# The bf16 high halves written by ScalarE instead of VectorE, in an eight-core attention and FFN layer

## The chip, the cores and the metric

The kernel runs on one Trainium2 chip, on 8 of its NeuronCores. All cores run the same program on their own share of the heads and rows; they exchange nothing. The metric is the device time in microseconds (us) of the slowest core. Engines are named as the profile names them: PE is TensorE's matmul and PEld its weight load, DVE is VectorE, ACT is ScalarE, POOL is GpSimd, SP is SyncE, which here only issues DMAs. A letter q behind a name (DVEq, SPq) is that engine's instruction queue.

## What is computed

The reference is one transformer layer in fp32, cut here to what the work consists of. B is 2, the sequence S is 4096, the width D is 2048, there are 16 heads of 128, and the FFN is 5632 wide.

```python
q, k, v = x @ wq.T, x @ wk.T, x @ wv.T         # 16 heads of 128
a1 = softmax(q1 @ k1.T * scale)                # q1, q2: the two halves of a head
a2 = softmax(q2 @ k2.T * scale)
out = (a1 - lam * a2) @ v                      # differential attention
normed = out / sqrt(mean(out*out) + eps) * 0.2
x = layernorm(x + t(normed) @ wo.T)
h = sigmoid(x @ Q(w1).T) * (x @ Q(w2).T)       # Q(w): ternary -1, 0, 1
x = layernorm(x + h @ Q(w3).T)                 # threshold from mean(abs(w))
```

To keep fp32-like accuracy on a bf16 matmul array, each fp32 operand a is held as two bf16 tiles: hi = bf16(a), and lo = bf16(a - hi). A product is then three matmuls (hi by hi, hi by lo, lo by hi), or two where the other operand is ternary and exact in bf16.

## The kernel before

The kernel is written out by hand. A small class, `Sched` (L30), collects operations in program order. For each it works out, from the names of what it reads and writes, on which other engine's count it has to wait; each engine then runs its own list in the order in which the program added to it. Two rules of `Sched.emit` matter here. A read or write behind an unfinished operation of the same engine puts a drain in front (L116). And a VectorE or ScalarE operation that reads PSUM first waits for the last PSUM read that the other of the two has been given (L110 to L115), so the two never read PSUM at the same time. `sch.fence()` makes every engine wait for all the others.

Each core works through four units u (two batches by two of its heads), and then the FFN. The pieces that the change or the prediction touches:

- **Weight splits**, three for each u (L409 to L414): one 128x2048 piece of wq, wk or wv is loaded by SP into the single buffer WRAW, and `split` (L332) makes its hi (L334) and lo (L336) tiles. The next load waits for the lo.
- **QKV steps**, 128 for each u (L417 to L435; 8 chunks sc4 of 512 columns, by 16 blocks dc). SP loads a 128x512 tile of x into one of two buffers XT4, `split` makes XPH4 and XPL4 (two buffers each), and nine 128x512 matmuls use them. The load of step i needs the split of step i-2 to be done, and the hi of step i needs the matmuls of step i-2 to be done. `qkv_step_load(i)` stands ahead of `qkv_step_mms(i-1)` in program order.
- **QKV tail**, one for each chunk, 32 in all (`qkv_tail`, L437): six passes of 128x512 out of PSUM, hi of q, k and v (L439, L441, L444) and then lo (L446, L449, L452), all on VectorE. Then ScalarE squares q, a selector matmul sums it, VectorE takes the maximum (L461), and the same for k. The matmuls of the next chunk stand behind this in TensorE's list.
- **Attention**: for each of 8 chunks qc of 512 queries, 32 rounds of `scores_exp` and `usums` (L527 to L574). At the end of a chunk come four rounds (t4) of a chain on VectorE (L606 to L628), two one-column ACTIVATEs for the rms (L630, L633), a scaling (L635), and `split` of a 128x128 tile into NH and NL. Behind that `gamma_step(5)` sums the absolute values of five pieces of the FFN weights; there are 132 pieces, so 27 of the 32 chunks have some and 5 have none.
- **Output projection** ("Wo" below), two row tiles for each u, eight steps jc for each (L646 to L679), 64 steps in all. SP loads 128x4096 fp32 (2 MB) of wo into the single buffer WOTRAW, `split` makes WOH and WOL, and 48 matmuls of 256 columns follow. The next load waits for the lo. After the layernorm of the tile, 16 TensorE transposes into one PSUM bank are each split out of PSUM into XLNH and XLNL (L703 to L708).
- **FFN, part A**, 176 steps hc (L759 to L783): SP loads w1 into F1RAW and POOL loads w2 into F2RAW (one buffer each), VectorE makes the ternary tiles (L764, L767, L774, L777), and for the step before, ScalarE takes a sigmoid (L752), VectorE multiplies (L754) and `split` makes a 128x256 tile of HIH and HIL. In VectorE's list the four ternary operations of step hc stand ahead of L754 and the split of step hc-1.
- **FFN, part B** (L790 to L829) has no split.

Of the kernel before, what the change touches and what calls it, by code (L numbers as in the profile page):

```python
# [7 lines left out]
AF = mybir.ActivationFunctionType  # L8
# [143 lines left out]
def build_nc(dbg=False, stop_u=4, do_ffn=True, stop_qc=None, stop_kt=None,  # L152
# [173 lines left out]
    def vop(fn, reads, writes):  # L326
        add("vector", fn, reads=reads, writes=writes)
# [2 lines left out]
        add("scalar", fn, reads=reads, writes=writes)  # L330

    def split(hi, lo, src, rkeys, hikey, lokey, scale=None):  # L332
        if scale is None:
            vop((lambda h, s: (lambda e: e.tensor_copy(h, s)))(hi, src),  # L334
                tuple(rkeys) + (hikey,), (hikey,))
            vop((lambda l, s, h: (lambda e: e.scalar_tensor_tensor(  # L336
                l, s, 1.0, h, op0=OP.mult, op1=OP.subtract)))(lo, src, hi),
                tuple(rkeys) + (hikey, lokey), (lokey,))
        else:
            vop((lambda h, s: (lambda e: e.tensor_scalar(  # L340
                h, s, scale, None, op0=OP.mult)))(hi, src),
                tuple(rkeys) + (hikey,), (hikey,))
            vop((lambda l, s, h: (lambda e: e.scalar_tensor_tensor(
                l, s, scale, h, op0=OP.mult, op1=OP.subtract)))(lo, src, hi),
                tuple(rkeys) + (hikey, lokey), (lokey,))

    def dump(nm, src_ap, keys):
        if dbg:
# [55 lines left out]
    for u in range(stop_u):  # L404
# [31 lines left out]

        def qkv_tail(sc4):  # L437
            qsl = slice(sc4 * 512, (sc4 + 1) * 512)
            vop((lambda d_: (lambda e: e.tensor_copy(d_, pb(0, 512))))(  # L439
                QH[:, qsl]), ("pb0", "qh"), ("qh",))  # L440
            vop((lambda d_: (lambda e: e.tensor_scalar(  # L441
                d_, pb(1, 512), CSCALE, None, op0=OP.mult)))(KH[:, qsl]),
                ("pb1", "kh"), ("kh",))
            vop((lambda d_: (lambda e: e.tensor_copy(d_, pb(2, 512))))(  # L444
                VH[:, qsl]), ("pb2", "vh"), ("vh",))
            vop((lambda l_, h_: (lambda e: e.scalar_tensor_tensor(  # L446
                l_, pb(0, 512), 1.0, h_, op0=OP.mult, op1=OP.subtract)))(
                QL[:, qsl], QH[:, qsl]), ("pb0", "qh", "ql"), ("ql",))
            vop((lambda l_, h_: (lambda e: e.scalar_tensor_tensor(  # L449
                l_, pb(1, 512), CSCALE, h_, op0=OP.mult, op1=OP.subtract)))(  # L450
                KL[:, qsl], KH[:, qsl]), ("pb1", "kh", "kl"), ("kl",))
            vop((lambda l_, h_: (lambda e: e.scalar_tensor_tensor(  # L452
                l_, pb(2, 512), 1.0, h_, op0=OP.mult, op1=OP.subtract)))(
                VL[:, qsl], VH[:, qsl]), ("pb2", "vh", "vl"), ("vl",))
            for col, pk in [(0, "pb0"), (1, "pb1")]:
                sc_ = 1.0 if col == 0 else CSCALE
                add("scalar", (lambda p_, s_: (lambda e: e.activation(
                    SQS4, p_, AF.Square, scale=s_)))(pb(col, 512), sc_),
                    reads=(pk, "sqs4"), writes=("sqs4",))
                mm(pb(3, 512), HSEL, SQS4, True, True, ("hsel", "sqs4"), ("pb3",))  # L460
                vop(lambda e: e.tensor_reduce(NXC, pb(3, 512, 0, 2), axis=AX.X,  # L461
                                              op=OP.max), ("pb3", "nxc"), ("nxc",))
                vop((lambda cl: (lambda e: e.tensor_tensor(
                    NX[0:2, cl:cl + 1], NX[0:2, cl:cl + 1], NXC, op=OP.max)))(col),
                    ("nxc", "nx"), ("nx",))
# [457 lines left out]
```

How the kernel before makes its waits and increments, by code:

```python
                    def body(e):  # L141
                        for it in streams[eng_name]:
                            if it[0] == "drain":
                                e.drain()
                            elif it[0] == "wait":
                                e.wait_ge(it[1], it[2])
                            else:
                                it[1](e).then_inc(it[2], it[3])
```

## Time and profile before

| what | us |
|---|---|
| median of the 2 timed runs | 12304.42 |
| lowest and highest of them | 12223.72, 12385.12 |
| the profiled execution | 12191.35 |
| its span, from the first to the last instruction of the slowest core (core 2) | 12189.8 |
| spans of the other cores | 12001.0 to 12186.6 |
| busy in the span: PE, DVE, ACT, POOL | 7822.4, 6665.0, 1490.4, 329.4 |

The profile is of one execution, and it was 113 us faster than the median of the timed runs, which themselves lie 161 us apart. Between its own time and its span lie 1.6 us. Busy time is summed over the whole span, though the stages have different limits: the four units u take about 8.1 ms and the FFN 4.1 ms. A DVE row with a small idle time behind another DVE row may begin before the one ahead has ended, because the records of neighbours overlap by up to 0.1 us. Line numbers are those of the kernel before; in the changed kernel all lines behind `split` lie 6 lower, and the hi half of `split` is L333 there.

### The profile page before, as it was taken

What the parts mean: (1) busy time and instruction counts of PE and PEld (TensorE: products, weight loads), DVE (VectorE), ACT (ScalarE), POOL (GpSimd) and SP (SyncE); (2) the same over time, 40 slices, a digit from 0 to 9 for tenths busy, and PEclk for the clock granted to TensorE, in tenths of its full rate; (3) what the DMA queues carried; (4) which work ended last, traced back from release to release, by engine and by line L of the source; (5) the groups of instructions that cost most, each with busy time, mean ns of one, the idle gap of its engine ahead of it and who ended that gap; (6) DMA issues with size and microseconds to landing.
All of it is one profiled execution on the core that took longest, in us unless ns stands there. A gap on an engine that the chain in (4) does not pass through costs nothing.

```text
span 12189.8 us, 127157 instructions; the slowest of 8 cores (12001.0 to 12189.8 us)
## 1 busy us (share of the span) xinstructions
PE 7822.4 (64%) x42140; PEld 4080.3 (33%) x42140; DVE 6665.0 (55%) x9880; ACT 1490.4 (12%) x2599; POOL 329.4 (3%) x316
## 2 busy tenths in 40 slices
PE   7776654876665376666547779547546655755764
PEld 3222222322222232222223223235435544534543
DVE  4555554445555455565544666556547636635654
ACT  0122220012222001222100233100000000000000
POOL 0000000000000000000000000000000000000000
PEclk8777776778777687888778889778778877877877
DMA  3111113311111331111232000146436535634643
GB/s 90 40 32 35 35 46 103 94 33 33 35 35 53 100 98 40 35 35 31 77 98 82 21 21 1 59 124 173 127 98 183 152 107 149 173 103 125 173 127 97
DMA packets 516587, 998.40 MB, mean 82 GB/s; under 512 B 20849, under 2 KB 177010, under 8 KB 514930
## 3 DMA queue, kind: packets, MB, share of 16 engines
q1 hardware_dynamic: 440306, 696.65, 20.1%
q0 software_dynamic: 75648, 293.62, 8.4%
q8 instruction: 359, 5.88, 0.2%
q14 instruction: 274, 2.24, 0.1%
HBM read 981.80 MB, written 8.39 MB: 81 GB/s over the span
## 4 chain that ended last, share of the span: by engine, by line
PE 39%; DMA 30%; DVE 18%; DVEq 8%; issue 4%; ACT 1%; ACTq 0%; SPq 0%; POOL 0%; POOLq 0%
PE ps L321 38%; DMA arena<-w2b 12%; DMA arena<-w3b 11%; DVEq L144 7%; DMA arena<-woT 5%; DVE arena L336 3%; DMA arena<-w1b 2%; DVE arena L334 2%; DVE arena L397 2%; DVE arena L823 2%; DVE arena L820 2%; DVE arena L774 2%; PE ps L322 1%; DMA arena<-xT 0%; DVE arena L618 0%
## 5 line engine op out<-in xcount | busy, mean ns | idle before, releaser
L321 PE MATMUL ps<-arena 128*128 128x256 bf16 (+3 forms) x41112 | 7539.1, 365 | 3230.4 <-DVE arena L547 882.8
L321 PEld LDWEIGHTS ps<-arena 128*128 128x128 bf16 (+2 forms) x41112 | 3944.4, 108 | 6802.8 <-issue 5209.9
L334 DVE CAST arena<-arena 128x512 bf16<-128x512 f32 (+4 forms) x892 | 461.2, 517 | 1173.0 <-DMA arena<-woT 567.3
L541 ACT ACTIVATE arena<-ps,arena 128x512 f32<-128x512 f32 x1024 | 703.7, 687 | 3018.6 <-PE ps L321 2036.9
L322 PE MATMUL ps<-arena 128*128 128x128 f32 (+3 forms) x1028 | 301.0, 332 | 1109.8 <-DVE arena L806 426.7
L547 DVE CAST arena<-arena 128x512 bf16<-128x512 f32 x1024 | 437.8, 428 | 825.1 <-PE ps L321 794.8
L336 DVE SCALAR_TENSOR_TENSOR arena<-arena 128x512 bf16<-128x512 f32 (+4 forms) x892 | 777.7, 872 | 87.6 <-issue 5.4
L551 DVE SCALAR_TENSOR_TENSOR arena<-arena 128x512 bf16<-128x512 f32 x1024 | 709.3, 693 | 97.7 <-issue 3.6
L820 DVE TENSOR_SCALAR arena<-arena 128x2816 bf16<-128x2816 f32 x128 | 215.8, 1686 | 952.1 <-DMA arena<-w3b 952.1
L555 DVE SCALAR_TENSOR_TENSOR arena<-arena 128x512 bf16<-128x512 f32 x1024 | 700.9, 684 | 0.0
L544 ACT ACTIVATE arena<-ps,arena 128x512 f32<-128x512 f32 x1024 | 697.1, 681 | 0.0
L397 DVE TENSOR_REDUCE arena<-arena 128x1 f32<-128x2048 f32 x132 | 301.5, 2284 | 659.0 <-DMA arena<-w1b 220.5
L322 PEld LDWEIGHTS ps<-arena 128*128 128x128 f32 (+3 forms) x1028 | 144.9, 162 | 1279.3 <-issue 1276.5
L549 DVE CAST arena<-arena 128x512 bf16<-128x512 f32 x1024 | 437.0, 427 | 156.1 <-ACT arena L544 87.6
L774 DVE TENSOR_SCALAR arena<-arena 128x2048 bf16<-128x2048 f32 x176 | 226.3, 1286 | 512.1 <-DMA arena<-w2b 512.1
L777 DVE SCALAR_TENSOR_TENSOR arena<-arena 128x2048 bf16<-128x2048 f32 x176 | 413.9, 2352 | 16.3
L767 DVE SCALAR_TENSOR_TENSOR arena<-arena 128x2048 bf16<-128x2048 f32 x176 | 413.9, 2352 | 16.3
L823 DVE SCALAR_TENSOR_TENSOR arena<-arena 128x2816 bf16<-128x2816 f32 x128 | 403.4, 3152 | 16.8 <-issue 10.5
L764 DVE TENSOR_SCALAR arena<-arena 128x2048 bf16<-128x2048 f32 x176 | 274.2, 1558 | 75.7 <-DMA arena<-w1b 75.5
L752 ACT ACTIVATE arena<-ps 128x256 f32<-128x256 f32 x176 | 67.6, 384 | 1999.9 <-PE ps L321 1973.5
L316 POOL DMA_DIRECT2D arena<-w2b x176 | 203.8, 1158 | 1948.6 <-DVE arena L754 1528.9
L316 POOL DMA_DIRECT2D arena<-xresg x64 | 34.5, 540 | 8030.9 <-DVE arena L400 5357.5
(83 smaller groups left out, 1267.9 us busy)
## 6 DMA issues: line engine op xcount, KB each, us to landing
arena<-w2b POOLq DMA_DIRECT2D x176, 1024.0 KB, 7.6
arena<-xT SPq DMA_DIRECT2D x512, 256.0 KB, 2.8
arena<-woT SPq DMA_DIRECT2D x64, 2048.0 KB, 8.6
arena<-w3b POOLq DMA_DIRECT2D x64, 1408.0 KB, 8.7
arena<-xresg POOLq DMA_DIRECT2D x64, 128.0 KB, 5.8
outp<-arena POOLq DMA_DIRECT2D x8, 1024.0 KB, 4.3
arena<-wqT SPq DMA_DIRECT2D x4, 1024.0 KB, 5.7
arena<-wkT SPq DMA_DIRECT2D x4, 1024.0 KB, 5.7
```

Source lines behind the costliest of these rows:

```text
L144: e.drain()
L321: (lambda d, l, r, s1, s2, t: (lambda e: e.matmul(d, l, r, start=s1, stop=s2) if not t else e.matmul(d, l, r, is_transpose=True)))(dst, lh ...
L322: d, l, r, start=s1, stop=s2) if not t else e.matmul(
L334: vop((lambda h, s: (lambda e: e.tensor_copy(h, s)))(hi, src), tuple(rkeys) + (hikey,), (hikey,))
L336: vop((lambda l, s, h: (lambda e: e.scalar_tensor_tensor(l, s, 1.0, h, op0=OP.mult, op1=OP.subtract)))(lo, src, hi), tuple(rkeys) + (hikey ...
L397: vop(lambda e: e.tensor_reduce(GCOL, YT, axis=AX.X, op=OP.add, apply_absolute_value=True), ("yt", "gcol"), ("gcol",))
L541: sop((lambda S_: (lambda e: e.activation(E1R, S_, AF.Exp, bias=M12[:, 0:1])))(S1), (k1, "m12", "e1r"), ("e1r",))
L544: sop((lambda S_: (lambda e: e.activation(E2R, S_, AF.Exp, bias=M12[:, 1:2])))(S2), (k2, "m12", "e2r"), ("e2r",))
L551: vop((lambda l_, h_: (lambda e: e.scalar_tensor_tensor(l_, E1R, 1.0, h_, op0=OP.mult, op1=OP.subtract)))(EL1[bs], EH1[bs]), ("e1r", f"eh1 ...
L555: vop((lambda l_, h_: (lambda e: e.scalar_tensor_tensor(l_, E2R, 1.0, h_, op0=OP.mult, op1=OP.subtract)))(EL2[bs], EH2[bs]), ("e2r", f"eh2 ...
L774: vop(lambda e: e.tensor_scalar(T2B2, F2RAW, -1.0, THV[1][:, 0:1], op0=OP.mult, op1=OP.is_gt), ("fw2", "th1", "t2b2"), ("t2b2",))
L823: vop((lambda p_: (lambda e: e.scalar_tensor_tensor(Q3H[p_], F3RAW, THV[2][:, 0:1], T3B, op0=OP.is_gt, op1=OP.subtract)))(par), ("fw3", "t ...
```

## The change

Every hi half that `split` made on VectorE is now made by ScalarE, as an ACTIVATE with the function Copy and the scale as a constant. The lo half stays on VectorE. The same is done to the three hi passes of `qkv_tail`. The hi passes of the attention loop (L547, L549) do not go through `split` and are not touched. Nothing else is changed: no buffer, no transfer, no matmul.

```diff
     def split(hi, lo, src, rkeys, hikey, lokey, scale=None):
-        if scale is None:
-            vop((lambda h, s: (lambda e: e.tensor_copy(h, s)))(hi, src),
-                tuple(rkeys) + (hikey,), (hikey,))
-            vop((lambda l, s, h: (lambda e: e.scalar_tensor_tensor(
-                l, s, 1.0, h, op0=OP.mult, op1=OP.subtract)))(lo, src, hi),
-                tuple(rkeys) + (hikey, lokey), (lokey,))
...
+        sop((lambda h, s, sc_: (lambda e: e.activation(
+            h, s, AF.Copy, scale=sc_)))(hi, src, 1.0 if scale is None else scale),
+            tuple(rkeys) + (hikey,), (hikey,))
+        vop((lambda l, s, h, sc_: (lambda e: e.scalar_tensor_tensor(
+            l, s, sc_, h, op0=OP.mult, op1=OP.subtract)))(
+            lo, src, hi, 1.0 if scale is None else scale),
+            tuple(rkeys) + (hikey, lokey), (lokey,))
...
         def qkv_tail(sc4):
             qsl = slice(sc4 * 512, (sc4 + 1) * 512)
-            vop((lambda d_: (lambda e: e.tensor_copy(d_, pb(0, 512))))(
+            sop((lambda d_: (lambda e: e.activation(d_, pb(0, 512), AF.Copy)))(
                 QH[:, qsl]), ("pb0", "qh"), ("qh",))
-            vop((lambda d_: (lambda e: e.tensor_scalar(
-                d_, pb(1, 512), CSCALE, None, op0=OP.mult)))(KH[:, qsl]),
+            sop((lambda d_: (lambda e: e.activation(
+                d_, pb(1, 512), AF.Copy, scale=CSCALE)))(KH[:, qsl]),
                 ("pb1", "kh"), ("kh",))
-            vop((lambda d_: (lambda e: e.tensor_copy(d_, pb(2, 512))))(
+            sop((lambda d_: (lambda e: e.activation(d_, pb(2, 512), AF.Copy)))(
                 VH[:, qsl]), ("pb2", "vh"), ("vh",))
```

What is issued in a row at two places. First VectorE's list in the Wo stage, steps 1 and 2 of the first tile, before (L334 is the hi of wo, L336 its lo, L665 adds the residual to a finished block; sem_dwot is the semaphore of the wo load):

```order
L334 CAST arena<-arena 128x4096 [waits sem_dwot]
L336 SCALAR_TENSOR_TENSOR arena<-arena 128x4096
L665 SCALAR_TENSOR_TENSOR arena<-ps,arena 128x256 [waits sem_tensor,sem_dxresg]
L334 CAST arena<-arena 128x4096 [waits sem_dwot]
L336 SCALAR_TENSOR_TENSOR arena<-arena 128x4096
```

VectorE's list at the same place, after (L659 is the L665 of before):

```order
L336 SCALAR_TENSOR_TENSOR arena<-arena 128x4096 [waits sem_dwot,sem_scalar]
L659 SCALAR_TENSOR_TENSOR arena<-ps,arena 128x256 [waits sem_tensor,sem_dxresg]
L336 SCALAR_TENSOR_TENSOR arena<-arena 128x4096 [waits sem_dwot,sem_scalar]
L659 SCALAR_TENSOR_TENSOR arena<-ps,arena 128x256 [waits sem_tensor,sem_dxresg]
L336 SCALAR_TENSOR_TENSOR arena<-arena 128x4096 [waits sem_dwot,sem_scalar]
```

And ScalarE's list from the last t4 round through that tile, after (L333 is the hi; before, the rows L333 were not there):

```order
L624 ACTIVATE arena<-arena 128x1 [waits sem_vector]
L627 ACTIVATE arena<-arena 128x1
L333 ACTIVATE arena<-arena 128x128 [waits sem_vector]
L333 ACTIVATE arena<-arena 128x4096 [waits sem_tensor,sem_vector,sem_dgw,sem_dwot]
L333 ACTIVATE arena<-arena 128x4096 [waits sem_dwot]
L333 ACTIVATE arena<-arena 128x4096 [waits sem_dwot,sem_vector,sem_tensor] x6
L688 ACTIVATE arena<-arena 128x1 [waits sem_vector]
```

The hi has left VectorE's list, and the lo now waits for ScalarE's count. The second place is the QKV tail. VectorE's list before, from the last split of a chunk (L446 to L452 are the lo passes, L461 the maximum):

```order
L334 CAST arena<-arena 128x512 [waits sem_dxt40,sem_tensor]
L336 SCALAR_TENSOR_TENSOR arena<-arena 128x512
L439 CAST arena<-ps 128x512 [waits sem_tensor]
L441 TENSOR_SCALAR arena<-ps 128x512 [waits sem_tensor]
L444 CAST arena<-ps 128x512 [waits sem_tensor]
L446 SCALAR_TENSOR_TENSOR arena<-ps,arena 128x512
L449 SCALAR_TENSOR_TENSOR arena<-ps,arena 128x512
L452 SCALAR_TENSOR_TENSOR arena<-ps,arena 128x512
L461 TENSOR_REDUCE arena<-ps 2x1 [waits sem_tensor,sem_scalar]
```

ScalarE's list there, after:

```order
L333 ACTIVATE arena<-arena 128x512 [waits sem_dxt40,sem_vector,sem_tensor]
L433 ACTIVATE arena<-ps 128x512 [waits sem_tensor]
L435 ACTIVATE arena<-ps 128x512 [waits sem_tensor]
L438 ACTIVATE arena<-ps 128x512 [waits sem_tensor]
L451 ACTIVATE arena<-ps 128x512 [waits sem_vector]
L451 ACTIVATE arena<-ps 128x512 [waits sem_tensor,sem_vector]
L333 ACTIVATE arena<-arena 128x512 [waits sem_dxt41]
```

And VectorE's, after (L440, L443 and L446 are now the three lo passes, L455 the maximum):

```order
L336 SCALAR_TENSOR_TENSOR arena<-arena 128x512 [waits sem_dxt40,sem_scalar,sem_tensor]
L440 SCALAR_TENSOR_TENSOR arena<-ps,arena 128x512 [waits sem_tensor,sem_scalar]
L443 SCALAR_TENSOR_TENSOR arena<-ps,arena 128x512 [waits sem_tensor]
L446 SCALAR_TENSOR_TENSOR arena<-ps,arena 128x512 [waits sem_tensor]
L455 TENSOR_REDUCE arena<-ps 2x1 [waits sem_tensor,sem_scalar]
```

The three hi passes have moved into ScalarE's list, and the first lo pass waits for all three of them.

## Rows read from the trace of the kernel before

**Rows 1.** The page: chain of work that ended last, shares by line.

```profile
PE ps L321 38%; DMA arena<-w2b 12%; DMA arena<-w3b 11%; DVEq L144 7%; DMA arena<-woT 5%; DVE arena L336 3%; DMA arena<-w1b 2%; DVE arena L334 2%; DVE arena L397 2%; DVE arena L823 2%; DVE arena L820 2%; DVE arena L774 2%; PE ps L322 1%; DMA arena<-xT 0%; DVE arena L618 0%
```

**Rows 2.** Groups by form, whole span: busy us, mean ns; idle before, releaser.

```profile
L334 DVE CAST arena<-arena 128x4096 bf16<-128x4096 f32 x64 | 146.8, 2294 | 567.3 <-DMA arena<-woT 567.3
...
L334 DVE CAST arena<-arena 128x2048 bf16<-128x2048 f32 x12 | 14.7, 1227 | 74.9 <-DMA arena<-wqT 26.2 <-DMA arena<-wvT 25.1 <-DMA arena<-wkT 23.6
...
L457 ACT ACTIVATE arena<-ps 128x512 f32<-128x512 f32 x64 | 38.2, 597 | 1626.0 <-DVE arena L452 1536.8 <-DVE arena L461 89.1
...
L752 ACT ACTIVATE arena<-ps 128x256 f32<-128x256 f32 x176 | 67.6, 384 | 1999.9 <-PE ps L321 1973.5 <-DVE arena L774 26.3
```

**Rows 3.** Timeline of Wo steps, 1901 to 1918 us: start, duration, instruction.

```profile
1901.48 2.29 DVE L334 CAST arena<-arena 128x4096 bf16<-128x4096 f32 x1 [8.43 <-DMA arena<-woT]
1903.87 4.42 DVE L336 SCALAR_TENSOR_TENSOR arena<-arena 128x4096 bf16<-128x4096 f32 x1
...
1908.37 0.37 SPq L316 DMA_DIRECT2D arena<-woT  x1
1908.77 7.80 PE L321 MATMUL ps<-arena 128*128 128x256 bf16 x48 [8.50 <-DVE arena L665]
...
1918.06 2.29 DVE L334 CAST arena<-arena 128x4096 bf16<-128x4096 f32 x1 [9.43 <-DMA arena<-woT]
```

**Rows 4.** Waits over the whole span: us in total, times, longest.

```profile
PE ps L321 <- ACT arena L457: 186.2, 64, 5.1
...
DVE arena L334 <- DMA arena<-xT: 50.7, 67, 2.6
```

**Rows 5.** Waits in the QKV stage of the first unit, 40 to 395 us.

```profile
PE ps L321 <- ACT arena L457: 38.1, 14, 3.8
```

**Rows 6.** Waits in the QKV stage of the third unit, 4280 to 4625 us.

```profile
PE ps L321 <- ACT arena L457: 43.9, 14, 4.7
...
PE ps L321 <- DVE arena L336: 5.3, 16, 0.4
```

**Rows 7.** Timeline of QKV steps and of a tail's begin, third unit.

```profile
4352.02 0.43 DVE L334 CAST arena<-arena 128x512 bf16<-128x512 f32 x1 [1.50 <-DMA arena<-xT]
...
4353.38 4.12 PE L321 MATMUL ps<-arena 128*128 128x512 bf16 x18 [0.41 <-DVE arena L336]
...
4356.55 0.43 DVE L334 CAST arena<-arena 128x512 bf16<-128x512 f32 x1 [1.60 <-DMA arena<-xT]
...
4365.99 0.69 DVE L439 CAST arena<-ps 128x512 bf16<-128x512 f32 x1
```

**Rows 8.** Windows, same stage: us, busy of PE, PEld, DVE, ACT, POOL, clock.

```profile
4280.00:4625.00 345.00, 289.80 (x1152) 115.69 (x1153) 180.71 (x325) 8.36 (x14) 0.00 (x0) 0.89 0.33 95
```

**Rows 9.** Timeline of one t4 round at the end of an attention chunk.

```profile
594.37 0.20 ACT L633 ACTIVATE arena<-arena 128x1 f32<-128x1 f32 x1
594.68 0.29 DVE L635 TENSOR_SCALAR arena<-arena 128x128 f32<-128x128 f32 x1 [0.78 <-ACT arena L633]
595.06 0.23 DVE L334 CAST arena<-arena 128x128 bf16<-128x128 f32 x1
595.39 0.29 DVE L336 SCALAR_TENSOR_TENSOR arena<-arena 128x128 bf16<-128x128 f32 x1
```

**Rows 10.** Timeline of FFN part A: its second step, and one further on.

```profile
8125.37 2.35 DVE L777 SCALAR_TENSOR_TENSOR arena<-arena 128x2048 bf16<-128x2048 f32 x1
...
8128.29 1.16 POOL L316 DMA_DIRECT2D arena<-w2b  x1 [13.90 <-DVE arena L777]
...
8309.86 2.35 DVE L777 SCALAR_TENSOR_TENSOR arena<-arena 128x2048 bf16<-128x2048 f32 x1
...
8312.64 0.29 DVE L334 CAST arena<-arena 128x256 bf16<-128x256 f32 x1
...
8312.77 1.15 POOL L316 DMA_DIRECT2D arena<-w2b  x1 [10.45 <-DVE arena L754]
...
8321.20 1.29 DVE L774 TENSOR_SCALAR arena<-arena 128x2048 bf16<-128x2048 f32 x1 [3.81 <-DMA arena<-w2b]
```

More of the change, by code:

```diff
@@ L332, in split @@
     def split(hi, lo, src, rkeys, hikey, lokey, scale=None):
-        if scale is None:
-            vop((lambda h, s: (lambda e: e.tensor_copy(h, s)))(hi, src),
-                tuple(rkeys) + (hikey,), (hikey,))
-            vop((lambda l, s, h: (lambda e: e.scalar_tensor_tensor(
-                l, s, 1.0, h, op0=OP.mult, op1=OP.subtract)))(lo, src, hi),
-                tuple(rkeys) + (hikey, lokey), (lokey,))
[L339 to L345, printed above, removed]
+        sop((lambda h, s, sc_: (lambda e: e.activation(
[5 more added lines that the diff above has]
+            tuple(rkeys) + (hikey, lokey), (lokey,))
     def dump(nm, src_ap, keys):
```

## The prediction

> **What bounds the kernel now.** I read the chain of waits first, because busy shares average over stages with different limits. It names the matmuls for 38% of the span, the w2b, w3b and woT loads for 12, 11 and 5%, and the two split lines L336 and L334 for 3 and 2% [rows 1]. So neither VectorE nor ScalarE limits the whole. The question is in which stage a split stands in the chain. The timelines answer that, stage by stage.
>
> In Wo everything is one ring: load, hi, lo, next load. The hi starts at 1901.48 and the next one at 1918.06, 16.58 us later: 2.29 for the hi, 0.10 to the lo, 4.42 for the lo, 0.08 to SP's issue and 9.69 until the next hi can start [rows 3]. The 48 matmuls take 7.80 us of it and TensorE waits 8.50 us before them. This is the part of the kernel where every added nanosecond of a split is paid.
>
> In the QKV steps TensorE mostly sets the pace, with the ring of load and split close behind. In the first unit only the tails made it wait; in the third it also waited 16 times for the lo, 5.3 us together [rows 5, 6]. There one ring of two steps takes 4.53 us (4352.02 to 4356.55), and its 18 matmuls 4.12 us, with 0.41 us of waiting [rows 7].
>
> In FFN part A the w2 load and its two ternary operations form the ring, and VectorE stands idle 3.81 us before L774 until the load lands [rows 10]. A split is no part of that ring.
>
> **The change part by part.** What a Copy costs on ScalarE: no row shows one of these shapes. L457 with 512 columns takes 597 ns and L752 with 256 takes 384 ns, so a column costs 213/256 = 0.832 ns [rows 2]; a one-column ACTIVATE out of SBUF takes 0.20 us [rows 9]. That makes 0.63 us at 512 columns, 1.91 us at 2048 and 3.61 us at 4096. The bounds are 0.777 ns a column (from 0.20 at one column to 0.597 at 512), which makes 3.38 us, and 1.166 ns (597/512, as if nothing were fixed), 4.78 us. I take 0.832, because both of its rows are wide. A handover from ScalarE to VectorE takes 0.11 us (L633 ends at 594.57, L635 starts at 594.68) [rows 9]; between two VectorE operations that depend on each other it is 0.09 to 0.10.
>
> *Wo, 64 steps.* The hi grows from 2294 ns [rows 2] to 3.61 us, the handover stays at 0.1. All of it lies in the ring, nothing hides it: 64 x 1.32 = +84.5 us. The bounds are 64 x 1.09 = +70 and 64 x 2.49 = +159. The Trainium skill has a price for the same operation ("ScalarE: Activation LUTs", section on what ACT_TABLE_LOAD costs): 186 ns plus 0.833 ns a column, estimated 3.60 us, by which this term would be +84; the trace of before cannot show it.
>
> *Weight splits, 12.* The same kind of ring with 2048 columns, 1.91 for 1.23 us [rows 2]: 12 x 0.68 = +8.
>
> *t4 rounds, 128.* From the end of L635 (594.97) to the lo (595.39) it is 0.42 us now [rows 9]. It becomes 0.11 + 0.31 + 0.11 = 0.53, with 0.31 for 128 columns. 128 x 0.11 = +14. VectorE's next round is queued behind the lo, and TensorE's next transposes wait for that round. In the five chunks without weight sums the first exponential also stands behind the last Copy on ScalarE, some 0.4 us each: +2. In the other 27 VectorE is busy with the sums, which hide it.
>
> *QKV steps, 512.* Hi and handover take 0.43 + 0.09 = 0.52 now and 0.63 + 0.11 = 0.74 then, so the ring grows by 0.22 us for each pair of steps. Where the ring is shorter than the matmuls, that is covered. Where it is not, it is paid. In 67 steps of the run the load came after everything else the split waited for [rows 4]; 67 x 0.22 = +15. The bounds are 0 and all 256 pairs, +56. SP has nothing else to issue in this stage.
>
> *QKV tails, 32.* Now VectorE makes six passes, and L439 starts only when VectorE is through with the last lo: at 4365.99, in the row behind it without waiting for TensorE [rows 7]. TensorE waits 43.9/7 = 6.27 us for a tail in the third unit, but 38.1/7 = 5.44 in the first, where slower matmuls let VectorE catch up, and 186.2/32 = 5.82 on average [rows 4 to 6]. ScalarE is idle there, so it can take each hi as its bank is finished. Then only the last hi is in the chain, at every clock as in the first unit: 0.60 + 0.11 against 0.69 + 0.09, which makes 5.44 - 0.07 = 5.37. The gain is 32 x 0.45 = -14. I see no gain beyond that, since the first lo must wait for the third hi (one rule of `Sched`). The bounds are -14 and +16, if each tail pays half a microsecond more for passes that do not overlap.
>
> *XLNH, 128 splits out of PSUM.* A pass of ScalarE out of PSUM is no dearer than VectorE's (597 ns at 512 columns in L457, 0.69 us in L439) [rows 2, 7], and one handover takes the place of one drain: 0, with bounds of 128 x 0.11 = 14 to either side.
>
> *FFN part A, 176.* The lo of HIL comes later by 0.11 + (0.20 + 0.21) + 0.11 - (0.10 + 0.29 + 0.10), about 0.14 us, and the next ternary operations are queued behind it. The 3.81 us of idle time before L774 covers it [rows 10]: 0. If that cover were gone, 176 x 0.14 = +25.
>
> The sum is 84.5 + 8 + 14 + 2 + 15 - 14 = +110 us, rounded. Against the profiled execution's own 12191.35 us (span 12189.8) that is 12301 us. The timed runs had a median of 12304.42, so 12414 us is what I expect of timed runs, 0.9% more. About 2%, 246 us, is what a measurement of this kernel can tell from no change.
>
> **The rivals.**
>
> *A: POOL's load starts earlier.* In part A the w2b load is issued at 8312.77, 0.13 us after VectorE's cast began at 8312.64. If the cast held it up, its leaving would move the load, the ring's longest member, forward by up to the cast's 0.29 us: 176 x 0.29 = -51, a sum of +59, 12363 us. Against it: the load starts 0.56 us after the end of L777 (8312.21) there, and in the second step, with no cast near, 0.57 us after it (8127.72 to 8128.29) [rows 10]. The Trainium skill has a rule for it ("SBUF — State Buffer", section on who interferes with whom): a cast or tensor_scalar of VectorE in a two-port mode locks GpSimd out of SBUF, and with it the writing of descriptors. By that rule the time could come out as in this rival; the two delays of 0.56 and 0.57 do not bear it out here.
>
> *B: the wo load gives some back.* The idle time before the hi was 8.43 us for one load and 9.43 for the next [rows 3]. Eight cores load 2 MB each in every ring; if the longer ring spreads them, the late ones may land like the early ones, up to 1.00 us sooner for 64 loads: a sum of +46, 12350 us. Against it: the load's share of the ring falls only from 9.69/16.58 to 9.69/17.90.
>
> *C: the QKV stage pays in full.* All 256 pairs pay 0.22 (+56), and the tails gain nothing: 110 + 41 + 14 = +165, 12469 us. For it: the third unit's ring of 4.53 is already above its 4.12 of matmuls. Against it: no wait for the lo in the first unit's rows, where a pair of matmul steps is slower.
>
> *D: slower by over 2%.* TensorE's granted clock falls in QKV. Nine matmuls of 512 columns take 2.06 us in the third unit's rows [rows 7], at a granted 0.89 of the full clock over the stage [rows 8]; at the lower level of 1.2 GHz they would take 9 x 0.427 = 3.84. If the waits for the lo, growing from 0.41 to 0.63, let the clock fall, each step costs 1.78 us more. It decides from 77 of the 512 steps on, (246 - 110)/1.78. With one unit's 128 steps at that level: +110 + 228 = +338, 12642 us. Against it: 16 waits of up to 0.41 went with a granted 0.89.
>
> **How the numbers follow.** The forecast gets 0.60, A 0.09, B 0.10, C 0.11, D 0.08. The last 0.02 is for faster by over 2%, which no row supports. Slower by over 2% is D and 0.03 of the rest, because the two timed runs lie 161 us apart: 0.11. Within 2% is what remains, 0.87. For the range, the terms' bounds reach to about 90 below the sum (the lower Wo end, rival A, no QKV cost) and 120 above it (Wo at +159 and part of C). Half the spread of the timed runs is 80. Added as squares these make 120 and 144, so 12290 to 12560.
>
> **What would show it right or wrong.** In the changed kernel's profile the 128x4096 ACTIVATE should take 3.6 us and the wo ring 17.9 us. PE's wait for the tail's square should be 5.4 us for each tail in every unit. PE's waits for the lo in QKV should grow in number and in size. The period of part A, and the 0.56 us from L777 to POOL's load, should stay. The forecast is wrong if the 4096-column pass is well off 3.6 us, if the wo load lands over 0.5 us sooner or later than now, or if the granted clock of the QKV and attention stages moves by more than 0.03.

## The result: slower

| kernel | median us | lowest to highest | runs |
|---|---|---|---|
| before, timed beside it | 12309.02 | 12037.59 to 12385.12 | 10 |
| changed | 12567.23 | 12492.76 to 12667.49 | 13 |

The time is 1.0377 times that of before, with a 95% interval of 1.0283 to 1.0471 (the two medians stand at 1.021). That is slower by over 2%. The forecast was 12414 us, within 2%; the measured 12567 lies 7 us above its range.

In one and the same kernel a die runs a part of its executions at a lower granted clock, which moves its cores by some 300 us whatever the kernel; the ratio leaves out executions in which the two dies differ by this, and the medians do not. The profiled execution of the changed kernel (12528.06 us, span 12526.5) shows it. From the list of its cores, each with its span and its mean granted clock:

```profile
core 2: 12429.5 us, clock 0.756
...
core 6: 12200.3 us, clock 0.780
...
die 0 (median of its cores): 12491.7 us, clock 0.756
die 1 (median of its cores): 12276.3 us, clock 0.779
```

And the windows of these two cores in the QKV stage of the first unit, at the same time (us; busy us of PE, PEld, DVE, ACT, POOL with counts; granted clock; DMA share; GB/s). Core 2:

```profile
100.00:112.00 12.00, 12.00 (x47) 4.96 (x46) 3.46 (x5) 3.15 (x5) 0.00 (x0) 0.81 0.37 111
```

Core 6:

```profile
100.00:112.00 12.00, 11.05 (x48) 4.15 (x47) 4.16 (x6) 3.15 (x5) 0.00 (x0) 1.00 0.40 121
```

Core 2 runs its matmuls at a granted 0.81 of full speed and TensorE is busy all 12 us. Core 6 has 1.00 and TensorE waits 0.95 us of the 12. (The Trainium skill knows such a level: "TensorE: Matmul & The Clock Gate", its section on seeing it yourself, gives 13/16 for a die on which a third core runs dense matmuls. All eight cores run the same code here, and a die is at 0.81 in one run and at 1.00 in the next, so the page's rule fits the height of the level and does not say when it comes.)

So from here on two measures are used. **At equal clock**: of all runs of a kernel, the mean span of those cores whose mean granted clock was 0.79 or more. It repeats well: before made 12018 us on one chip and 12022 on another; the changed kernel made 12208 in the runs above and 12210 in a later set. **By stage**: the time between the same instructions in the trace of a core at the high clock.

At equal clock the change costs 12209 - 12020 = **+189 us, 1.6%**. Drawing whole runs again at random (11 of before, 13 of the changed kernel had such cores) gives 177 to 200 for it in 95 of 100 drawings. With the limit set at 0.78 or 0.795 in place of 0.79 the difference is 180 or 188. The forecast change was +110.

**The profile after.** The chain of work that ended last, on the slowest core, shares by line:

```profile
PE ps L321 37%; DMA arena<-w2b 12%; DMA arena<-w3b 10%; DVEq L144 6%; DMA arena<-woT 4%; DVE arena L336 3%; ACT arena L333 3%; DMA arena<-w1b 2%; DVE arena L391 2%; DVE arena L817 2%; DVE arena L814 2%; DVE arena L768 2%; PE ps L322 1%; DMA arena<-xT 1%; DVE arena L771 0%
```

Against [rows 1] L334 with 2% has left and ACT L333 with 3% has come: the hi is on the path as before, and dearer there. The passes themselves (groups by form; busy us, mean ns; idle before, releaser):

```profile
L333 ACT ACTIVATE arena<-arena 128x512 bf16<-128x512 f32 x512 | 321.5, 629 | 927.2 <-PE ps L321 851.8 <-DMA arena<-xT 53.1 <-DVE arena L336 22.0
...
L333 ACT ACTIVATE arena<-arena 128x4096 bf16<-128x4096 f32 x64 | 231.4, 3616 | 981.5 <-DMA arena<-woT 846.6 <-PE ps L321 134.9
...
L333 ACT ACTIVATE arena<-ps 128x128 bf16<-128x128 f32 x128 | 35.5, 277 | 168.0 <-PE ps L322 168.0
...
L333 ACT ACTIVATE arena<-arena 128x2048 bf16<-128x2048 f32 x12 | 22.9, 1909 | 96.3 <-DMA arena<-wvT 35.3 <-DMA arena<-wkT 33.7 <-DMA arena<-wqT 27.3
```

They cost what was forecast: 3616 ns for the 4096 columns (3.61), 1909 (1.91) and 629 (0.63), against 2294 ns and 1227 ns on VectorE [rows 2].

**Where the time went**, by stage, us, beside what the prediction had said. The weight splits run from a unit's first wq load to its first x hi, QKV from there to the last maximum, attention from the first exponential to the first wo load, Wo from the first wo load of a tile to the layernorm's first reduction, the layernorm from there to the last of the 16 splits. QKV and attention are means over the cores that had the full clock in all four units (six of before, four of the two traces of the changed kernel in QKV and six in attention). The other rows came out alike at either clock and are means over all cores:

| stage | before | changed | difference | predicted |
|---|---|---|---|---|
| weight splits | 118 | 126 | +8 | +8 |
| QKV, 4 units | 1436 | 1483 | +47 | +1 (steps +15, tails -14) |
| attention with t4 | 4810 | 4812 | +2 | +16 |
| Wo, 8 tiles | 1086 | 1196 | +110 | +84.5 |
| layernorm and its transposes, 8 tiles | 255 | 273 | +18 | 0 |
| FFN part A | 2166 to 2207 | 2130 to 2217 | not resolved | 0 |
| FFN part B | 1796 | 1797 | 0 (within 2) | 0 |

Part A took 2094 to 2217 us on the cores of the ten traces, whether or not the kernel touches it, so small differences there say nothing. The others sum to 185, against 189 of the equal-clock spans.

The growth is seen in three places. First the wo ring, core 6 of the changed kernel (timeline: start, duration, instruction, idle before):

```profile
1985.72 3.62 ACT L333 ACTIVATE arena<-arena 128x4096 bf16<-128x4096 f32 x1 [13.47 <-DMA arena<-woT]
1989.44 4.43 DVE L336 SCALAR_TENSOR_TENSOR arena<-arena 128x4096 bf16<-128x4096 f32 x1 [12.01 <-ACT arena L333]
1993.95 0.37 SPq L316 DMA_DIRECT2D arena<-woT  x1
...
2003.57 3.62 ACT L333 ACTIVATE arena<-arena 128x4096 bf16<-128x4096 f32 x1 [14.23 <-DMA arena<-woT]
```

The period is 17.85 us here, in the same order as in [rows 3], with the same 0.10 us from hi to lo (1989.34 to 1989.44). From SP's issue to the next hi it is 9.62 us; over the 56 inner steps of a core the mean is 9.2 to 9.5 now and was 9.0 to 9.1 before. Of that growth 0.08 us lie between the landing of the load and the hi: ScalarE has three waits in its list ahead of the hi (for the load, for VectorE and for TensorE) and goes through them one by one, VectorE had one. The rest lies between issue and landing, 9.0 to 9.3 us against 8.9.

Second, QKV at the high clock:

```profile
101.24 0.63 ACT L333 ACTIVATE arena<-arena 128x512 bf16<-128x512 f32 x1 [1.36 <-DMA arena<-xT]
102.04 0.69 DVE L336 SCALAR_TENSOR_TENSOR arena<-arena 128x512 bf16<-128x512 f32 x1 [1.29 <-PE ps L321]
...
105.47 4.22 PE L321 MATMUL ps<-arena 128*128 128x512 bf16 x18 [0.49 <-DVE arena L336]
```

The hi ends at 101.87 and the lo begins at 102.04: the handover is 0.17 us here, as in 467 of the core's 512 steps, not 0.11. And TensorE's waits over the whole span, core 6 of before (us in total, times, longest):

```profile
PE ps L321 <- ACT arena L457: 199.3, 64, 6.0
PE ps L321 <- DVE arena L336: 161.3, 117, 33.2
PE ps L322 <- DVE arena L336: 112.1, 120, 1.3
```

Core 6 of the changed kernel:

```profile
PE ps L321 <- DVE arena L336: 217.1, 223, 33.2
PE ps L321 <- ACT arena L451: 174.2, 64, 4.3
PE ps L322 <- DVE arena L336: 130.1, 120, 1.4
```

TensorE's waits for a lo nearly doubled in number, from 117 to 223, and cost 56 us more. The tails (L451 is the L457 of before) gave 25 us back: 174.2/32 = 5.44 us each. The last row is the third place, the transposes of the layernorm, which wait 18 us more for the split of the one before. Before, core 6, from the end of a lo to the next transpose:

```profile
1867.76 0.29 DVE L336 SCALAR_TENSOR_TENSOR arena<-ps,arena 128x128 bf16<-128x128 f32 x1
...
1868.20 0.45 PE L322 MATMUL ps<-arena 128*128 128x128 f32 x1 [0.93 <-DVE arena L336]
```

The same in the changed kernel, core 6:

```profile
1887.99 0.29 DVE L336 SCALAR_TENSOR_TENSOR arena<-ps,arena 128x128 bf16<-128x128 f32 x1 [1.23 <-ACT arena L333]
...
1888.56 0.45 PE L322 MATMUL ps<-arena 128*128 128x128 f32 x1 [1.11 <-DVE arena L336]
```

The gap grows from 0.15 to 0.28 us (0.15 and 0.26 on average). The bank now has two readers, ScalarE and VectorE, and TensorE goes through two waits where it had one.

### The profile page after: what moved, and what is told of

Its sections match the earlier page's. It is cut to its first block, busy times and chain, and to the rows that moved or that the text cites. A ratio compares the mean times of both kernels' runs of the same rounds, so it can differ in the third digit from the quotient of the medians.

```text
span 12526.5 us, 130126 instructions; the slowest of 8 cores (12196.8 to 12526.5 us)
## 1 busy us (share of the span) xinstructions
PE 8000.5 (64%) x41725; PEld 4133.5 (33%) x42140; DVE 6093.8 (49%) x8764; ACT 2262.0 (18%) x3715; POOL 329.2 (3%) x316
## 4 chain that ended last, share of the span: by engine, by line
PE 38%; DMA 30%; DVE 16%; DVEq 7%; issue 5%; ACT 4%; ACTq 0%; SPq 0%; POOL 0%; POOLq 0%
PE ps L321 37%; DMA arena<-w2b 12%; DMA arena<-w3b 10%; DVEq L144 6%; DMA arena<-woT 4%; DVE arena L336 3%; ACT arena L333 3%; DMA arena<-w1b 2%; DVE arena L391 2%; DVE arena L817 2%; DVE arena L814 2%; DVE arena L768 2%; PE ps L322 1%; DMA arena<-xT 1%; DVE arena L771 0%
## 5 line engine op out<-in xcount | busy, mean ns | idle before, releaser
L321 PE MATMUL ps<-arena 128*128 128x256 bf16 (+3 forms) x40697 | 7721.4, 372 | 3377.8 <-DVE arena L545 926.3
L321 PEld LDWEIGHTS ps<-arena 128*128 128x128 bf16 (+2 forms) x41112 | 3999.7, 109 | 7075.7 <-issue 5646.4
L336 DVE SCALAR_TENSOR_TENSOR arena<-arena 128x512 bf16<-128x512 f32 (+4 forms) x892 | 776.7, 872 | 1910.7 <-ACT arena L333 1227.2
L333 ACT ACTIVATE arena<-arena 128x512 bf16<-128x512 f32 (+4 forms) x892 | 688.4, 773 | 2642.5 <-PE ps L321 986.7
L549 DVE SCALAR_TENSOR_TENSOR arena<-arena 128x512 bf16<-128x512 f32 x1024 | 700.6, 684 | 0.0
L771 DVE SCALAR_TENSOR_TENSOR arena<-arena 128x2048 bf16<-128x2048 f32 x176 | 413.8, 2351 | 16.3
```

What stands on the lines that cost most here:

```text
L321: (lambda d, l, r, s1, s2, t: (lambda e: e.matmul(d, l, r, start=s1, stop=s2) if not t else e.matmul(d, l, r, is_transpose=True)))(dst, lh ...
L333: sop((lambda h, s, sc_: (lambda e: e.activation(h, s, AF.Copy, scale=sc_)))(hi, src, 1.0 if scale is None else scale), tuple(rkeys) + (hi ...
L336: vop((lambda l, s, h, sc_: (lambda e: e.scalar_tensor_tensor(l, s, sc_, h, op0=OP.mult, op1=OP.subtract)))(lo, src, hi, 1.0 if scale is N ...
L549: vop((lambda l_, h_: (lambda e: e.scalar_tensor_tensor(l_, E2R, 1.0, h_, op0=OP.mult, op1=OP.subtract)))(EL2[bs], EH2[bs]), ("e2r", f"eh2 ...
```

## The experiments

Three theories are set against one another. The first: each part costs what its ring grows by, turn by turn, at any clock that doesn't hide it. The second: ScalarE's added work lowers TensorE's granted clock, and that makes the time. The third: it is the longer Wo ring that lowers the clock.

Each kernel ran beside before on the same chip, the first four on one chip and the others on another. The table has the reported times and then the equal-clock span with the number of core spans behind it. Differences are taken from the equal-clock column (before as 12020, the changed kernel as 12209, each over all its sets), since the reported medians of before alone were 12315 and 12646 in the two sets.

| kernel | median us, lowest to highest | runs | equal clock us | against |
|---|---|---|---|---|
| before, first chip | 12315, 12043 to 12667 | 11 | 12018 (24) | |
| e1_wo_back | 12463, 12115 to 12694 | 8 | 12097 (32) | changed -112 |
| e2_x_back | 12629, 12388 to 12782 | 6 | 12149 (20) | changed -60 |
| e3_tail_only | 12547, 12123 to 12639 | 8 | 11984 (28) | before -36 |
| e4_wo_pad | 12307, 12145 to 12519 | 7 | 12131 (30) | before +111 |
| before, second chip | 12646, 12033 to 12695 | 11 | 12022 (26) | |
| e5_after_4buf | 12511, 12165 to 12798 | 6 | 12017 (22) | changed -192 |
| e6_tail_4buf | 12359, 11958 to 12639 | 7 | 11925 (20) | before -95 |
| e7_changed_again | 12762, 12260 to 12856 | 8 | 12210 (29) | before +190 |
| e8_ln_only | 12668, 12387 to 12702 | 3 | 12039 (8) | before +19 |

**The Wo hi back on VectorE.** In the changed kernel, for wo alone:

```diff
+    def split(hi, lo, src, rkeys, hikey, lokey, scale=None, hi_dve=False):
+        if hi_dve:
+            vop((lambda h, s: (lambda e: e.tensor_copy(h, s)))(hi, src),
+                tuple(rkeys) + (hikey,), (hikey,))
...
-                      f"woh{par}", f"wol{par}")
+                      f"woh{par}", f"wol{par}", hi_dve=True)
```

> The changed kernel with the hi of wo (128x4096) back on VectorE, everything else as changed. Theory 1 (each part costs what its ring grows by): the Wo stage, 1317 to 1329 us in the changed kernel's profile, falls back to about 1210 us on every core, so at the same granted clock the time falls by 100 to 110 us; the QKV stages stay at 1495 us where the clock is not capped. Theory 2 (ScalarE's extra work makes the chip grant TensorE less): ScalarE still makes 828 of 892 hi tiles, so the granted clock stays as low as in the changed kernel (0.75 to 0.78 for the slower die) and the time falls by no more than the 105 us. Theory 3 (the longer Wo ring puts more cores of a die into dense matmuls at once, and so the clock falls): the clock goes back to the kernel before's 0.78 to 0.80 and the time falls by over 200 us.

At equal clock it is 112 us faster than the changed kernel, or 77 slower than before. Its Wo stage took 1106 us, 90 less than the changed kernel's 1196; 64 x 1.32 = 84.5 had been forecast for the pass, and the shorter list of waits ahead of the hi gives back the 0.08 us a load as well. But 20 us above before's 1086 remain, though the split of wo is that of before. The other 22 of the 112 are not placed; part A, which the edit does not touch, took 2094 to 2162 us in its trace, less than in most others. The second Wo tile of its second unit (windows; columns as above), core 6:

```profile
3965.00:4102.00 137.00, 60.16 (x384) 44.86 (x384) 56.65 (x25) 0.21 (x1) 4.30 (x8) 0.69 0.41 131
```

The same tile of the changed kernel:

```profile
3992.00:4141.00 149.00, 61.06 (x385) 45.62 (x384) 38.49 (x16) 29.21 (x9) 4.30 (x8) 0.67 0.37 120
```

**The x tiles' hi back on VectorE**, by the same argument in the QKV steps of the changed kernel:

```diff
-                  f"xph4{par}", f"xpl4{par}")
+                  f"xph4{par}", f"xpl4{par}", hi_dve=True)
```

> The changed kernel with the hi of the x tiles (128x512) back on VectorE; the QKV tail stays on ScalarE. Theory 1: at an uncapped clock the QKV stages fall from 1494 us to below the 1432 to 1445 us of before, by the tail's gain of some 14 us, so 1420 to 1435; the time falls by 60 to 75 us at the same clock. Theory 2: clock as low as in the changed kernel. If instead the tail was what cost, QKV stays at 1480 or more.

It is 60 us faster at equal clock, and its QKV stage took 1414 us on its six cores at the full clock against 1483: -69. One unit of it, the second, core 2:

```profile
2113.00:2472.00 359.00, 302.09 (x1160) 120.51 (x1184) 170.77 (x313) 23.86 (x40) 0.00 (x0) 0.89 0.30 93
```

The same unit of before, core 6:

```profile
2080.00:2437.00 357.00, 293.21 (x1160) 117.64 (x1184) 186.41 (x337) 9.55 (x16) 0.00 (x0) 0.91 0.31 93
```

And of the changed kernel, core 6:

```profile
2122.00:2499.00 377.00, 303.54 (x1160) 118.17 (x1183) 116.49 (x185) 101.43 (x166) 0.00 (x0) 0.90 0.31 88
```

From the first to the last of these there are 18 us for 64 pairs of steps, 0.28 us for each pair, at the same clock and with as much matmul time. That is the whole growth of hi and handover, (0.63 + 0.17) - (0.43 + 0.09) = 0.28. So close to every pair pays, and not 67 of 256. On a core at 0.81 the picture is another: a unit took 385 us on core 2 of before and 385 on core 2 of the changed kernel. There the slower matmuls cover the split.

**The tail alone.** Before, with the three hi passes of `qkv_tail` on ScalarE and nothing else:

```diff
-            vop((lambda d_: (lambda e: e.tensor_copy(d_, pb(0, 512))))(
+            sop((lambda d_: (lambda e: e.activation(d_, pb(0, 512), AF.Copy)))(
```

(and likewise for k and v).

> The kernel before with only the three hi passes of the QKV tail on ScalarE. Theory 1: TensorE's wait for the tail's square falls from 5.82 us to about 5.4 us for each tail, 10 to 20 us less in all, so 0.999 of the kernel before's time: same. Theory 2 (ScalarE's work costs clock): 96 more ACTIVATEs are few, no change of the clock. Rival: the passes run one behind the other and the tail grows by up to 0.5 us, +16 us.

It is faster than before, by 36 us at equal clock. TensorE's wait for a tail, core 4:

```profile
PE ps L321 <- ACT arena L457: 172.1, 64, 3.8
```

172.1/32 = 5.38 us, the 5.37 that was forecast, against 6.10 to 6.24 on the six cores of before at the full clock. The QKV stage took 1395 to 1421 us on four such cores, a mean of 1412 against 1436, so 25 of the 36 us are placed; the rest is not.

**Wo longer, with no ScalarE work.** Before, with one more VectorE cast of 2816 columns ahead of the hi, which the hi then overwrites. It lengthens the ring by about what the change does:

```diff
+                vop((lambda d: (lambda e: e.tensor_copy(
+                    d, WOTRAW[:, 0:2816])))(WOH[par][:, 0:2816]),
+                    ("wotraw", f"woh{par}"), (f"woh{par}",))
```

> The kernel before with one more VectorE cast of 2816 columns in each of the 64 steps of Wo, between the load and the hi, about 1.6 us: the ring grows as in the changed kernel, but ScalarE gets no work. Theory 1: Wo stage 1210 + 64 x 1.65 = about 1315 us, time +105 us at the same clock. Theory 2: the granted clock stays as before (0.78 to 0.80), so +105 us in all. Theory 3 (the ring's length alone brings the lower clock): the slower die's clock falls to 0.75 to 0.77 and the time rises by 200 us or more.

It costs 111 us at equal clock, and Wo took 1194 us, as long as in the changed kernel (1196), with ScalarE idle. The tile of the second unit, core 6:

```profile
3956.00:4106.00 150.00, 61.41 (x385) 45.56 (x384) 70.04 (x34) 0.00 (x0) 4.30 (x8) 0.67 0.37 119
```

The mean granted clock over its runs was 0.782, and 0.771 for before in the same set. So the third theory falls: with the longer Wo ring alone the clock was not lower. And the load still landed 8.8 to 8.9 us after its issue, as in before, so a longer ring does not bring the later landing.

**Four buffers for the x tiles**, in the changed kernel:

```diff
-    XT4 = [a_(SCRB + 512 * i, 512) for i in range(2)]
+    XT4 = [a_(SCRB + 512 * i, 512) for i in (0, 1, 4, 5)]
...
-            dma("sync", XT4[par], src, writes=(f"xt4{par}",))
-            split(XPH4[par], XPL4[par], XT4[par], (f"xt4{par}",),
+            dma("sync", XT4[dc % 4], src, writes=(f"xt4{dc % 4}",))
+            split(XPH4[par], XPL4[par], XT4[dc % 4], (f"xt4{dc % 4}",),
```

> The changed kernel with four load buffers for the x tiles instead of two, so that a load no longer waits for the split two steps back. Theory 1 (in QKV the ring of load and split is longer than the matmuls of a pair of steps, and the change made it longer): the ring is opened, the QKV stages of an uncapped core fall from 1494 us to 1300 to 1400, and L336's and L333's late loads go; the time falls by 90 to 190 us at the same clock. Rival (the handover from ScalarE or the PE's own order is what costs): QKV stays at 1470 or more.

QKV took 1328 us on cores 4 and 5, the two at the full clock in all units, instead of 1473 to 1493, and the kernel is 192 us faster than the changed one, level with before (12017 and 12020). QKV accounts for 155 of the 192; six of its cores also had a short part A (2128 to 2142 us), which the edit does not touch. Its second unit, core 4:

```profile
2075.00:2409.00 334.00, 287.20 (x1160) 122.58 (x1183) 117.31 (x185) 102.41 (x166) 0.00 (x0) 0.90 0.34 98
```

ScalarE does as much there as in the changed kernel (x166), and 43 of the 377 us are gone. What the hi cost in QKV was thus the ring of load and split: with two buffers the load of step i waits for the split of step i-2. The hi's wait for the load fell to one instance, where core 6 of the changed kernel shows 93.9 us in 78:

```profile
ACT arena L334 <- DMA arena<-xT: 1.4, 1, 1.4
```

**The best of both**: before, with the tail on ScalarE and four buffers, the splits on VectorE.

> The kernel before with only the tail on ScalarE and four load buffers: the version that theory 1 takes for the best. QKV on an uncapped core 1422 us with two buffers, 1300 to 1370 with four; Wo (1208), LN (379) and the rest as in the kernel before. Cores at a clock of 0.79 or more: 11984 less 50 to 120, so 11860 to 11930. Rival (TensorE's matmuls already set the pace of a step in the kernel before): QKV 1400 or more, no gain beyond the tail's 25 us.

It has 11925 us at equal clock: 95 us, 0.8%, faster than before (81 to 115 by the same random drawing, from four runs), and faster than the changed kernel by 284. Its second unit on core 4 takes 2 us less than the one above:

```profile
2095.00:2427.00 332.00, 285.09 (x1160) 122.57 (x1184) 170.90 (x313) 23.85 (x40) 0.00 (x0) 0.91 0.33 99
```

Over all four units, QKV took 1328 and 1330 us on the two cores of this kernel at the full clock, and 1329 and 1328 in the one above. So once the buffers are there, it does not matter in QKV which engine writes the hi of x. Between the two kernels lie 92 us. Wo alone differs by 115 (1084 against 1198), the layernorm by 17 and the weight splits by 9; part A, longer here by some 50, takes the rest back.

**The changed kernel once more**, to measure the clock and not the code.

> The changed kernel once more, beside the kernel before on one chip. Theory 1: cores at a clock of 0.79 or more take 12190 to 12230 us against 12010 to 12020, +190; the mean clock over all cores and runs is that of the kernel before within 0.01, so the medians differ by 150 to 300 us. Theory 2 or 3 (the change lowers the granted clock): the slower die's mean clock is lower than before's by 0.015 or more again.

Its slower die had a mean granted clock of 0.745 against 0.739 for before in the same set. In the first set it was 0.755 (changed), and before beside e1 to e4 had 0.759. So no lowering of the clock by the change can be seen. The ratio in this set was 1.0187, with an interval of 0.981 to 1.057, which settles nothing by itself. Its lowest run, 12259.57, stands 227 us above before's lowest, 12032.75, which is 1.9%.

**The layernorm's split alone**, in before, three timed runs.

> The kernel before with only the hi of the 128 splits out of PSUM (XLNH) on ScalarE. Theory 1: the layernorm and transpose stages grow from 379 to 397 us, the other stages stay, the wo load's time to the hi stays at 9.0 us. If the wo load's time rises to 9.2 to 9.4 us here too, ScalarE in the program makes it later, wherever it works.

```diff
+            if hi_act:
+                sop((lambda h, s: (lambda e: e.activation(h, s, AF.Copy)))(hi, src),
+                    tuple(rkeys) + (hikey,), (hikey,))
...
-                      "xlnh", "xlnl")
+                      "xlnh", "xlnl", hi_act=True)
```

The layernorm stage took 274 us on every core against 255 to 256 in the kernels without this edit, the whole of the +18. Wo grew as well, from 1086 to 1110 us; the equal-clock span grew by only 19 (9 to 27 by random drawing, from two runs with such cores), so some 20 us went elsewhere. The group of the wo hi, core 0:

```profile
L338 DVE CAST arena<-arena 128x4096 bf16<-128x4096 f32 x64 | 146.8, 2294 | 589.5 <-DMA arena<-woT 589.5
```

Core 6 of the kernel with the Wo hi back on VectorE, where the layernorm's hi is on ScalarE as well:

```profile
L334 DVE CAST arena<-arena 128x4096 bf16<-128x4096 f32 x64 | 146.8, 2294 | 586.7 <-DMA arena<-woT 586.7
```

The tail alone, core 4, where it is on VectorE:

```profile
L334 DVE CAST arena<-arena 128x4096 bf16<-128x4096 f32 x64 | 146.8, 2294 | 559.4 <-DMA arena<-woT 559.4
```

The idle time before the wo hi is 567.3 us in before [rows 2]. Over four or five cores each, it is 559 to 570 us in before and in the tail-only kernel, and 584 to 596 in the two kernels whose XLNH hi is on ScalarE: some 23 us over 64 loads, 0.36 us a load, with the Wo steps' own split unchanged.

## Why the prediction was wrong

**The Wo term** (+84.5) had the pass and the handover right: 3616 ns and 0.10 us. The stage grew by 110, since the hi began 9.2 to 9.5 us after SP's issue instead of 9.0: 0.08 us for the longer list of waits ahead of it on ScalarE, the rest a later landing. Both were put at nothing. The statement that the ring would be 17.9 was met in single steps (17.85); the mean went from 15.9 to between 17.4 and 17.7, for the step quoted in [rows 3], with its 16.58, was a long one. Its duration did not enter the sum.

**The QKV steps** (+15) are the step that failed. The sentence was "In 67 steps of the run the load came after everything else the split waited for" [rows 4]. The 67 are the steps that the profile puts down to the load. It puts a wait for two things down to the one whose count moved last before the start. The hi waits for the load and for TensorE, and TensorE's count moves with each matmul, every 0.23 us at the full clock, so it mostly moves once more in the 0.16 us between a load's landing and the hi, whether or not the hi needed that matmul. Three rings from before, core 6:

```profile
2098.64 0.69 DVE L336 SCALAR_TENSOR_TENSOR arena<-arena 128x512 bf16<-128x512 f32 x1
...
2100.56 0.69 DVE L336 SCALAR_TENSOR_TENSOR arena<-arena 128x512 bf16<-128x512 f32 x1
2102.35 0.43 DVE L334 CAST arena<-arena 128x512 bf16<-128x512 f32 x1 [1.10 <-PE ps L321]
2102.87 0.69 DVE L336 SCALAR_TENSOR_TENSOR arena<-arena 128x512 bf16<-128x512 f32 x1
2104.26 0.43 DVE L334 CAST arena<-arena 128x512 bf16<-128x512 f32 x1 [0.70 <-DMA arena<-xT]
...
2106.53 0.43 DVE L334 CAST arena<-arena 128x512 bf16<-128x512 f32 x1 [1.06 <-PE ps L321]
```

Each hi starts 3.0 us after the end of the lo two steps back, whose buffer its load had to wait for (3.02, 3.01, 2.97), whether the row names TensorE or the load. In the trace the hi began exactly 0.16 us behind the landing of its load in 414 of the 512 steps of this core, of which 115 are put down to the load; on core 2 in 245, of which 67. Two of core 2's units had the slower matmuls (384 to 385 us a unit, against 359 in the other two), and there it was 25 and 13 of 128 steps, against 104 and 103 in the other two. So the count was short twice: by the name given to the wait, and by a core that ran half of its units at another clock. The runs showed 256 pairs at 0.28 us, 72 us at most and 67 to 69 measured. The bound, +56, was too low as well, since the handover is 0.17 us in this stage and was taken from a t4 round. Rival C had the steps right, that all pairs pay, and the tails wrong.

**The tails** (-14) were right in mechanism and in figure, 5.44 and 5.38 us for the 5.37 forecast. Measured from cores at the high clock the gain is 25 us in TensorE's waits, since a tail of before costs 6.23 us there and not core 2's average of 5.82.

**XLNH** (0, bounds of 14) was wrong: +18, or 0.14 us a split. The pass out of PSUM is even shorter on ScalarE (277 ns) than VectorE's was (292), so all of it lies in the handovers, which the term had taken as equal to one drain: 0.11 us from the lo to TensorE's next transpose, 0.05 from TensorE to the hi, and 0.01 from hi to lo.

**t4** (+16) cost 2; a round within a chunk grew from 4.44 to 4.53 us, 0.09 and not 0.11, and why the stage shows less than 128 times that is not known. **The weights** (+8) cost 8. **FFN part A** (0) shows no cost that can be told from its own variation.

**The rivals.** A: POOL's load in part A still starts 0.56 us after L771, the L777 of before, and the stage did not shrink beyond its variation; so the cast had not held it up. B: the wo load gave nothing back, it came later. D: the granted clock of the second unit's QKV is 0.90 where it was 0.91, each core's share of the span at the lower level of 1.2 GHz is 0.39 to 0.41 in both traces, and over the runs the clock did not fall.

**The level.** The stages sum to +185 us where +110 was forecast: 46 of the missing 75 are QKV, 25 Wo and 18 the layernorm, less 14 of t4. The reported difference of the medians is larger, 258 us. All 32 timed runs of before together have a median of 12343 us, not 12304 or 12309, and the changed kernel's 21 have 12571: +228. At equal clock it is +189, 1.6%. So the verdict "slower by over 2%", which the reported ratio gives, holds both the change's cost and a difference of clock between the runs of the first set: four of before's ten had under 12250 us, and none of the changed kernel's 13 had under 12439, the same limit moved up by 189. Only 21 of the 112 core spans of the changed kernel in that set were at 0.79 or more, and 29 of 64 in the later one. How much of the 3.77% is the one and how much the other cannot be had more exactly than by the equal-clock spans. That the measured 12567 fell outside the range at all is thus in part the luck of that set. That the cost was over half as large again as forecast is not. The chance given to "slower", 0.11, was too small even so: the sum was held to be within 2% with too little room for three mis-sized terms on the same side.

## What to carry to other kernels

A ring that is shorter than the matmuls on one core can be longer on another core of the same execution, when the granted clocks differ: price a longer step on the core with the highest clock, and there for each turn of the ring. Do not count such turns by the name that the profile gives to a wait for two things; compare the start with the landing of the load (on core 2, 67 waits are named after it and in 245 it was last). Moving a pass to an idle engine pays where it runs beside the other passes (the tails, -25 us) and costs its full difference where it heads a chain of load, hi, lo and next load (+85 in Wo for the pass alone); more buffers for the load took that cost away in QKV, and together with the moved tails they made before itself 95 us faster. And compare spans of cores at equal granted clock where a whole kernel moves by more than the effect from run to run.

## What was not expected of the hardware

The granted clock: 0.81 on one die and 1.00 on the other in the same 12 us of the same program, with mean clocks of a core from 0.72 to 0.80 from run to run and a span some 300 us longer where it was low.

The price of a wait. In the traces every semaphore that an operation waits for is an entry of its own in the engine's list, and they are passed one after another even when all are met: the entries follow each other by 0.07 us on VectorE, 0.055 on ScalarE and 0.14 on TensorE. So the handover from ScalarE to VectorE is 0.10 us before the lo of wo and 0.17 before the lo of x, whose second wait is for TensorE's count. And a pass that goes to another engine lengthens the lists of its neighbours.

The wo load landed later in each of the kernels whose layernorm split uses ScalarE: over the inner steps of a core its mean is 8.8 to 9.0 us after the issue in before and in the three kernels with that split on VectorE, 8.9 to 9.5 in the others. Why is open. The first tile has it already, though no such split has run by then: from issue to hi it is 8.9 to 9.2 us there in before (mean 9.0 over the eight cores), 9.0 to 9.4 with the layernorm's split alone (9.25) and 9.0 to 9.7 with the Wo hi back on VectorE (9.45). So it is not the working of those splits that delays the load. The kernel that has nothing else shows that it comes with this edit; what links them was not found.
